# Row and column groups of TensorE for several heads at once, and other PSUM banks, in a four-layer graph network

**Profile.** The page is one execution under the profiler, slowest core; times in us unless marked ns, Lnnn a source line. Parts: engine busy times, 40 slices in busy tenths (PEclk is TensorE's granted clock), DMA queues, the critical chain, the costliest instruction groups (busy, mean ns, idle before and its releaser), DMA issues. The chain is left out here.

```text
span 424.7 us, 7625 instructions; the slowest of 8 cores (417.6 to 424.7 us)
## 1 busy us (share of the span) xinstructions
PE 379.9 (89%) x2822; PEld 327.0 (77%) x2822; DVE 248.6 (59%) x689; ACT 211.0 (50%) x537; POOL 170.2 (40%) x196
## 2 busy tenths in 40 slices
PE   3999889998979898997999988999999999899991
PEld 3898568786958677996677877788688777799990
DVE  2953562655254857655638557555724657977536
ACT  2437645665756653155444035995747774311330
POOL 5759943410841571458202755320013030142462
PEclk9869979998989999998599999999999999999996
DMA  7820001012121110000000000000000000000001
GB/s 176 282 90 13 19 21 51 2 30 96 33 68 51 49 27 25 2 2 1 26 1 18 8 26 1 2 27 1 2 2 0 2 3 0 2 0 2 2 0 49
DMA packets 7620, 12.82 MB, mean 30 GB/s; under 512 B 800, under 2 KB 3872, under 8 KB 7456
## 3 DMA queue, kind: packets, MB, share of 16 engines
q1 hardware_dynamic: 7584, 12.34, 9.9%
HBM read 11.29 MB, written 1.05 MB: 29 GB/s over the span
## 5 line engine op out<-in xcount | busy, mean ns | idle before, releaser
L811 ACT ACTIVATE S<-S,nmax 128x256 f32<-128x256 f32 x128 | 63.8, 500 | 45.5 <-DVE nmax L1082 45.3
L1082 DVE CUSTOM_DVE_ANT_0 S<-bank,nb 128x256 f32<-128x256 f32 x128 | 48.2, 421 | 49.1 <-PE bank L1261 44.8
L612 POOL TENSOR_TENSOR rstd<-rstd,power 128x2 f32<-128x2 f32 x20 | 15.3, 765 | 125.9 <-DVE rstd L1027 125.9
L781 ACT ACTIVATE PT<-bank 128x512 f32<-128x512 f32 x66 | 38.7, 589 | 33.9 <-PE bank L1441 24.1
L1441 PE MATMUL bank<-ident,S 128*128 128x128 f32 x256 | 43.8, 294 | 5.6 <-ACT S L811 3.1
L1124 DVE TENSOR_TENSOR hl<-hf,hh 128x512 fp32r<-128x512 f32 x31 | 28.8, 946 | 33.3 <-POOL hh L671 33.2
L1266 PE MATMUL bank<-tTh,WH 128*128 128x256 f32 x176 | 47.3, 300 | 0.8 <-ACT tTh L781 0.8
L1268 PE MATMUL bank<-tTh,WL 128*128 128x256 f32 x176 | 45.2, 288 | 0.0
L671 POOL TENSOR_SCALAR hh<-hf 128x512 fp32r<-128x512 f32 x31 | 20.4, 659 | 55.9 <-ACT hf L831 24.9
L1441 PEld LDWEIGHTS bank<-ident,S 128*128 128x128 f32 x256 | 30.0, 148 | 15.4 <-issue 5.5
L1259 PE MATMUL bank<-kh,qh 32*128 32x256 f32 x128 | 38.2, 343 | 2.6 <-DVE kl L1070 1.9
(11 more groups left out here) (256 smaller groups left out, 982.3 us busy)
## 6 DMA issues: line engine op xcount, KB each, us to landing
rc<-weights SPq DMA_DIRECT2D x22, 256.0 KB, 2.7
rowv<-rows SPq DMA_DIRECT2D x1, 1280.0 KB, 12.3
xin<-x SPq DMA_DIRECT2D x4, 256.0 KB, 3.0
adjb<-adj SPq DMA_DIRECT2D x4, 256.0 KB, 3.1
out<-res_y SPq DMA_DIRECT2D x4, 256.0 KB, 2.1
S<-weights SPq DMA_DIRECT2D x3, 256.0 KB, 5.8
hf<-weights SPq DMA_DIRECT2D x1, 512.0 KB, 12.1
res_y<-weights SPq DMA_DIRECT2D x1, 512.0 KB, 12.5
```

The source lines that it names most:

```text
L781: e.activation(dst, src, ACT.Copy).then_inc(done, 1)
L811: e.activation(S[:, h % SLOTS, r, :], S[:, h % SLOTS, r, :], ACT.Exp, bias=nmax[:, h % SLOTS, r:r + 1], scale=-1.0, accum_out=rsum[:, r, h ...
L1082: e.tensor_tensor_reduce(S[:, h % SLOTS, r, :], halved(h % 2)[:, r, :], nbias[s][a][:, r, :], 1.0, 3.3e38, ALU.add, ALU.min, nmax[:, h % S ...
```

**Old kernel.**

| | before |
|---|---|
| time, median of 3 (lowest to highest) | 425.68 us (425.43 to 427.88) |
| the profiled execution's own time | 426.49 us |
| its span on the slowest core | 424.7 us |
| PE busy | 379.9 us, 89% |
| DVE busy | 248.6 us, 59% |
| ACT busy | 211.0 us, 50% |
| POOL busy | 170.2 us, 40% |
| granted TensorE clock of that core | 0.948 |

**Task.**

```python
def attention(x, adj, Wq, bq, Wk, bk, Wv, bv, bias):     # L0 and L1; 8 heads of 32 features
    q = (x @ Wq + bq).reshape(b, n, 8, 32)
    k = (x @ Wk + bk).reshape(b, n, 8, 32)
    v = (x @ Wv + bv).reshape(b, n, 8, 32)
    scores = jnp.einsum('bnhd,bmhd->bhnm', q, k) / np.sqrt(32) + bias   # bias: -inf where adj == 0
    attn = jax.nn.softmax(scores, axis=-1)
    return jnp.einsum('bhnm,bmhd->bnhd', attn, v).reshape(b, n, 256)
```

**Modification.** TensorE makes the scores of two heads in one step, `pair`, with the products of the two heads taking turns; VectorE and ScalarE still take one head at a time. `pv` takes four heads in one step instead of two. PT has 4 slots and S has 4. Transposed probabilities go to bank 2 for even heads and bank 4 for odd ones. The stages that used bank 4 use banks 5, 6 and 7, and `recip_turn` uses bank 2 in place of bank 0. The loads, bias products and scaling of the first three weights (q0, k0, v0) have a semaphore and a bank each in place of one for all three. The list STEPS has a new order throughout, 4 steps of `pair` for 8 steps of `score` on TensorE, and half the steps of `pv`. The space that the runtime's DMA scratch takes is 8192 bytes.

```diff
-SLOTS = 3
+SLOTS = 4
+FOLD_BANK = {"q0": 3, "k0": 2, "v0": 1}
-        PT = sb("PT", [P, 2, DC, D])
+        PT = sb("PT", [P, HPC, DC, D])
+        def turn_bank(src):
+            return {"in": 7, "norm": 5, "sum": 7, "l1": 7, "z2": 6, "l2": 5}[src]
+        def turn_p_bank(h):
+            return 2 + 2 * (h % 2)
...
             def turn_p(s, a, h):            # ScalarE
...
-                if h >= 2:
-                    after(pv_mm, ("pv", s, a, h // 2 * 2 - 1))
-                copy(flat(PT[:, h % 2, :, :]), bank[:, 2, :], turn_p_ok)
+                if h >= HPC:
+                    after(pv_mm, ("pv", s, a, (h // HPC - 1) * HPC + HPC - 1))
+                copy(flat(PT[:, h % HPC, :, :]), bank[:, turn_p_bank(h), :], turn_p_ok)
...
             def score(s, a, h):             # VectorE
...
-                wait(score_mm, "score", alone=True)
+                after(score_mm, ("pair", s, a, h // 2))
...
-            def score(s, a, h):             # TensorE
-                c, p = h // HPC, h % HPC * HD
-                if h == 0:
+            def pair(s, a, i):
+                if i == 0:
                     wait(qk_lo, "qk_low", 4)
-                    if t.recent("recip_turn"):
-                        wait(recip_sb, "recip_turn")
-                if h >= 2:
-                    wait(score_max, "score", 2, 4)
+                if t.recent("score"):
+                    wait(score_max, "score", 2)
+                c = 2 * i // HPC
                 for r in range(RT):
-                    ins = mm3(halved(h % 2)[:, r, :],
-                              (qh[p:p + HD, s, c, r * P:r * P + P], ql[p:p + HD, s, c, r * P:r * P + P]),
-                              (kh[p:p + HD, s, c, :], kl[p:p + HD, s, c, :]))
+                    for n, (left, right) in enumerate(((qh, kh), (qh, kl), (ql, kh))):
+                        for one in (2 * i, 2 * i + 1):
+                            p = one % HPC * HD
+                            ins = e.matmul(halved(one % 2)[:, r, :], left[p:p + HD, s, c, r * P:r * P + P], right[p:p + HD, s, c, :],
+                                           start=n == 0, stop=n == 2)
                 ins.then_inc(score_mm, 1)
...
             def turn_p(s, a, h):            # TensorE
-                if h >= 1:
-                    wait(turn_p_ok, "turn_p", 1, 1)
+                if t.value("turn_p", 1, 2) > 0:
+                    wait(turn_p_ok, "turn_p", 1, 2)
+                if h % 2 == 0 and t.recent("recip_turn"):
+                    wait(recip_sb, "recip_turn")
...
             def pv(s, a, h):
...
+                c = h // HPC
                 for k in range(DC):
-                    for one in (h - 1, h):
-                        c, p = one // HPC, one % HPC * HD
-                        ins = e.matmul(halved(3)[p:p + HD, c, :], V[:, s, k, one * HD:one * HD + HD], PT[:, one % 2, k, :],
+                    for j in range(HPC):
+                        p, one = j * HD, c * HPC + j
+                        ins = e.matmul(halved(3)[p:p + HD, c, :], V[:, s, k, one * HD:one * HD + HD], PT[:, j, k, :],
                                        start=k == 0, stop=k == DC - 1)
...
             def recip_turn(s, a):
-                after(score_max, ("score", s, a, H - 1), 2)
+                wait(turn_p_ok, "turn_p")
...
-                        ins = e.transpose(halved(0)[:, c, r * P:r * P + P], nx[:, s, r, c * P:c * P + P], ident[:, :])
+                        ins = e.transpose(halved(2)[:, c, r * P:r * P + P], nx[:, s, r, c * P:c * P + P], ident[:, :])
...
-            def fold_first():               # TensorE, before the first products
-                e.wait_ge(first_in, 16 * len(FIRST))
+            def fold_first(name):
+                e.wait_ge(first_in[name], 16)
```

More of the change, by code:

```diff
@@ L78 @@
 STEPS = [
[L79 to L118, removed]
@@ L124 @@
[L124 to L128, removed]
@@ L134 @@
[L134 to L137, removed]
-    ("norm", 1, "in"), ("gates_hid", 1, "r"), ("prep_mask", 1), ("norm", 0, "fin"), ("wd", 1, 3), ("relu", 1),
@@ new lines @@
+    ("load_first", "k0"), ("prep_mask", 0), ("residual", 0, "in"), ("load_first", "v0"), ("load_adj", 1, 0),
+    ("norm", 1, "in"), ("qk", 0, 0), ("prep_copy", 1), ("qk_low", 0, 0), ("second",), ("v", 0, 0), ("pair", 0, 0, 0),
+    ("score", 0, 0, 0), ("prep_bias", 1), ("load_second",), ("score", 0, 0, 1), ("split", "w1", 0), ("fold_w1",),
+    ("pair", 0, 0, 1), ("turn_p", 0, 0, 1), ("turn_p", 0, 0, 0), ("turn", 1, "in"), ("score", 0, 0, 2),
+    ("score", 0, 0, 3), ("split", "w1", 1), ("residual", 1, "in"), ("turn_low", 1, "in"), ("split", "w1", 2),
@@ new lines @@
+    ("pair", 0, 0, 2), ("score", 0, 0, 4), ("qk", 1, 0), ("turn_p", 0, 0, 2), ("score", 0, 0, 5), ("pair", 0, 0, 3),
+    ("turn_p", 0, 0, 3), ("score", 0, 0, 6), ("score", 0, 0, 7), ("qk_low", 1, 0), ("recip", 0, 0), ("prep_mask", 1),
+    ("pv", 0, 0, 3), ("split", "w1", 3), ("turn_p", 0, 0, 4), ("turn_p", 0, 0, 5), ("turn_p", 0, 0, 6),
+    ("turn_p", 0, 0, 7), ("pair", 1, 0, 0), ("recip_turn", 0, 0), ("score", 1, 0, 0), ("v", 1, 0), ("load_ring",),
+    ("score", 1, 0, 1), ("pv", 0, 0, 7), ("pair", 1, 0, 1), ("heads", 0, 0), ("split", "w2", 0), ("score", 1, 0, 3),
@@ new lines @@
+    ("split", "w2", 1), ("turn_p", 1, 0, 1), ("heads_low", 0, 0), ("score", 1, 0, 2), ("proj", 0, "o0"),
+    ("pair", 1, 0, 2), ("turn_p", 1, 0, 0), ("turn_p", 1, 0, 3), ("stats", 0, "mid"), ("turn_p", 1, 0, 2),
+    ("score", 1, 0, 5), ("score", 1, 0, 4), ("norm", 0, "mid"), ("turn", 0, "norm"), ("turn_p", 1, 0, 5),
+    ("split", "w2", 2), ("split", "w2", 3), ("pv", 1, 0, 3), ("split", "q1", 0), ("split", "k1", 0), ("pair", 1, 0, 3),
+    ("turn_low", 0, "norm"), ("up", 0, 0), ("turn_p", 1, 0, 4), ("up", 0, 1), ("up", 0, 2), ("up", 0, 3),
@@ new lines @@
+    ("down", 0, 0), ("down", 0, 1), ("residual", 0, "mid"), ("down", 0, 2), ("score", 1, 0, 6), ("turn_p", 1, 0, 6),
+    ("up_low", 0, 0), ("up_low", 0, 1), ("down", 0, 3), ("score", 1, 0, 7), ("up_low", 0, 2), ("up_low", 0, 3),
+    ("split", "v1", 0), ("mlp_sum", 0), ("turn_p", 1, 0, 7), ("turn", 0, "sum"), ("fold_o1",), ("turn_low", 0, "sum"),
+    ("qk", 0, 1), ("recip", 1, 0), ("pv", 1, 0, 7), ("recip_turn", 1, 0), ("v", 0, 1), ("qk_low", 0, 1),
+    ("heads", 1, 0), ("pair", 0, 1, 0), ("score", 0, 1, 1), ("split", "o1", 0), ("score", 0, 1, 0), ("heads_low", 1, 0),
@@ new lines @@
+    ("fold2", 0), ("pair", 0, 1, 1), ("score", 0, 1, 2), ("proj", 1, "o0"), ("score", 0, 1, 3), ("turn_p", 0, 1, 0),
+    ("stats", 1, "mid"), ("norm", 1, "mid"), ("fold2", 1), ("pair", 0, 1, 2), ("turn_p", 0, 1, 1), ("score", 0, 1, 5),
+    ("turn", 1, "norm"), ("turn_p", 0, 1, 2), ("turn_p", 0, 1, 3), ("split", "wd", 1), ("residual", 0, "x2"),
+    ("residual", 1, "mid"), ("score", 0, 1, 4), ("pair", 0, 1, 3), ("turn_low", 1, "norm"), ("score", 0, 1, 6),
+    ("up", 1, 0), ("up_low", 1, 0), ("pv", 0, 1, 3), ("up_low", 1, 1), ("turn_p", 0, 1, 5), ("up", 1, 1),
@@ new lines @@
+    ("turn_p", 0, 1, 6), ("up", 1, 2), ("up", 1, 3), ("down", 1, 0), ("up_low", 1, 2), ("score", 0, 1, 7),
+    ("down", 1, 1), ("down", 1, 2), ("split", "wd", 0), ("down", 1, 3), ("up_low", 1, 3), ("mlp_sum", 1),
+    ("turn_p", 0, 1, 7), ("split", "wd", 2), ("turn", 1, "sum"), ("split", "wd", 3), ("keeps", 1), ("split", "ri", 0),
+    ("turn_low", 1, "sum"), ("turn_p", 0, 1, 4), ("qk", 1, 1), ("recip_turn", 0, 1), ("v", 1, 1), ("recip", 0, 1),
+    ("qk_low", 1, 1), ("keeps", 0), ("pv", 0, 1, 7), ("pair", 1, 1, 0), ("heads", 0, 1), ("score", 1, 1, 1),
@@ new lines @@
+    ("heads_low", 0, 1), ("score", 1, 1, 0), ("turn_adj", 0), ("proj", 0, "o1"), ("pair", 1, 1, 1), ("stats", 0, "l1"),
+    ("turn_p", 1, 1, 0), ("turn_p", 1, 1, 1), ("score", 1, 1, 2), ("turn_p", 1, 1, 2), ("score", 1, 1, 3),
+    ("centre", 0, "l1"), ("split", "rh", 0), ("pair", 1, 1, 2), ("norm", 0, "l1"), ("turn", 0, "l1"),
+    ("score", 1, 1, 5), ("turn_p", 1, 1, 3), ("turn_low", 0, "l1"), ("residual", 0, "l1"), ("a2", 0),
+    ("load_adj", 0, 1), ("score", 1, 1, 4), ("split", "zh", 0), ("score2", 0), ("pair", 1, 1, 3), ("pv", 1, 1, 3),
@@ new lines @@
+    ("split", "nh", 0), ("masks", 0), ("turn_p2", 0), ("turn_p", 1, 1, 4), ("score", 1, 1, 6), ("split", "zi", 0),
+    ("count", 0), ("score", 1, 1, 7), ("count_low", 0), ("z2", 0), ("split", "ni", 0), ("spread", 0, 0),
+    ("recip", 1, 1), ("turn_p", 1, 1, 7), ("turn_p", 1, 1, 6), ("turn", 0, "z2"), ("turn_low", 0, "z2"),
+    ("proj", 0, "vo2"), ("stats", 0, "l2"), ("centre", 0, "l2"), ("norm", 0, "l2"), ("recip_turn", 1, 1),
+    ("spread", 0, 1), ("turn", 0, "l2"), ("hidden", 0), ("agg", 0, 0), ("load_x", 0, 1), ("agg", 0, 1),
@@ new lines @@
+    ("turn_low", 0, "l2"), ("agg_low", 0, 0), ("agg_low", 0, 1), ("turn_p", 1, 1, 5), ("agg", 0, 2), ("prep_copy", 0),
+    ("agg", 0, 3), ("wd", 0, 0), ("gates_hid", 0, "r"), ("stats", 0, "in"), ("residual", 1, "x2"), ("wd", 0, 1),
+    ("wd", 0, 2), ("agg_low", 0, 2), ("wd", 0, 3), ("relu", 0), ("agg_low", 0, 3), ("relu_low", 0),
```

(127 more changed lines are left out.)

113 lines of the change are left out of this document (43 added, 70 removed).

**Effect.** The kernel now needs 5.1% less time.

The changed kernel takes 404.11 us (median of 4 runs, 403.60 to 404.99), where the kernel before took 425.56 us in the same rounds. The ratio is 0.949, with a 95% interval of 0.945 to 0.953, so it is 21.5 us faster.

The account below looks back on a forecast made before the run. The prediction took TensorE, busy 379.9 of 424.7 us, to set the time. It summed 425.7 - 18 (scores) - 13 (values) - 2 (banks, first weights) + 6 (longer waits) = 399 us, range 387 to 413 us.

Parts of the forecast that it names:

- Scores: TensorE's score products: alternating row groups overlap, so a pair costs about one head's 0.90 us; 11 to 29 us saved, 18 taken.
- Values: TensorE's pv calls: four heads side by side on column groups remove 16 calls of 1.0 us; 13 us saved.
- Banks and first weights: Transposes' waits on their bank lose about 1 us of 2.3, and the start perhaps 1 us; 2 us saved.
- Given back: TensorE's waits for VectorE to read both score banks and for four copies before pv grow by a guessed 6 us.
- the ways to the other side: No score saving as weight loads don't overlap; waits and lower clock outweigh 13 us: 430 us; slower by over 1%: 0.04.
- The rival: TensorE's weight loads don't overlap between row groups; coarser groups and lower clock cost over 13 us: 430 us; slower chance 0.04.

**Why the prediction was right, and where it was off.**

The forecast was 399 us, 26.7 us less than before, in a range of 387 to 413; 404.1 us were measured, 21.5 us less. Its main idea, that TensorE's stream sets the time and that the change shortens it, was right. Its terms missed to both sides, and part of the misses cancelled: scores gave 16.2 us of the 18, values 16.3 in place of 13, and 11.3 us came back in place of 6.

**The main cause.** Products of different heads run at the same time, on different row groups for scores and different column groups for values. Shown by taking it away as far as could be, with the rest of the change in place: with all scores of a pair on one row group and the values on two column groups the kernel took 438.3 us, 34 us more than with them (404.1), and more than the kernel before (425.6), which already had part of both. In that kernel the scores of odd heads and half of the values' result are left out, while the count of products is the same. Against the kernel before it shows no gain from the new list of steps, the banks and the buffers by themselves: it is 12.7 us slower, and its scores alone take 10.0 us more.

**Scores, "a pair costs what one head costs, minus 18 us": right in kind, 1.8 us too high.** Twelve products take 0.97 us in place of 1.25 to 1.80. Over the span they take 16.2 us less of the stream (18.9 us at the full rate). Part of it comes only with products in turns: with the even head's six issued ahead of the odd head's the kernel took 411.1 us, 7 us more.

**Values, "minus 13 us": right in kind, sized low for the stream.** Sixteen passes take 1.07 us where eight took 1.06; the stream is 16.3 us shorter. But it reaches the end only in small part: with the values alone put back on two column groups (half of the heads' results overwritten, the count of passes the same), their stream grew by 13.6 us and the kernel took 407.65 us, 3.5 us more. The intervals of these two kernels overlap, so even the 3.5 us are not clear of noise. Most of the difference goes with the clock: 0.928 with four groups in the mean, 0.956 with two on the four cores compared, where passes that the edit does not touch took 9.4 us less. So the terms of the sum do not simply add up to the end, as the prediction took them to.

**Banks and first weights, "minus 2 us": half right.** The transposes' wait on their bank fell from 2.3 to 0.5 us. With a semaphore for each of the first weights, TensorE's first pass comes 1.1 us earlier in the mean over the cores (5.7 in place of 6.8 us). On the slowest core the first scores still start later, at 22.3 us where it was 21.2, with the values' projection, 1.7 us, now ahead of them.

**Given back, "6 us": the step that missed.** It was 11 us. The gaps between passes grew by 8.2 us (30.1 to 38.3 in the mean); on the slowest core the scores' wait for VectorE to read their banks grew from 0.7 to 5.6 us, as the prediction expected of one set of banks instead of an alternation. It did not name the transposes' wait for normalised rows of VectorE, which grew as much, from 2.3 to 7.3 us. The other 3.1 us are passes that the change does not touch and that ran longer, since the mean granted clock fell from 0.951 to 0.928. Those same passes take 282.2 us before and 279.3 us after when passes at 1.2 GHz are counted half, so it is the clock and not the work: their time lost at 1.2 GHz grew from 12.9 to 18.9 us. The prediction had named a lower clock only among the ways to the other side, and put it at nothing in its sum. That one of the long gaps leads to such a stretch was shown: with GpSimd making a mask 4 us earlier, a 3.0 us wait of TensorE went, and the kernel took 398.2 us, 6 us less than the changed kernel; its passes took 3.7 us less and its gaps 1.9 us less. VectorE's wait for that mask, 4.1 us, stood in the kernel before too, where TensorE's wait behind it was 2.2 us. That 398.2 us is near the 399 us forecast is chance: the prediction did not have this edit.

**The rival, "weight loads keep their pace and the scores save nothing, 430 us": refuted.** A load of 32 rows by 128 columns lasts as long as one of 128 rows (194 and 196 ns in the kernel before). The Trainium skill says the same, "TensorE: Matmul & The Clock Gate", section "LDWEIGHTS (loading the stationary operand)": the columns set the time. On one row group the rival's pace shows: there each load with its product takes 0.12 us, 0.24 us for two, and the scores would gain nothing. But loads overlap too when their row groups differ: two loads and two products go by every 0.12 us. The Trainium skill, "TensorEngine Tiling (Array Packing)", section "Key Properties", states that different tiles can load weights and multiply in parallel, and this trace agrees.

What stays open: how much of the higher clock of the kernel with two column groups comes from its timing and how much from its other data. Its longest wait for the score banks between 165 and 200 us was 1.6 us in place of 3.0, and three of its four cores spent nothing at 1.2 GHz from 165 to 230 us, where the changed kernel spent 17.9 us in the mean; but with all scores of a pair on one row group as well, and the same data lost, the clock was 0.916. What the new list of steps is worth apart from the overlap that it makes possible was not measured alone.
